# An expert loop whose rings are all two steps long

**Profile.** One profiled execution on the slowest core, in us unless ns is written; L12 is line 12 of the kernel. 1 busy time (PEld: TensorE's weight loads), 2 busy tenths in 40 slices (PEclk: granted clock), 3 DMA queues, 4 the chain that ended last, 5 costly groups with the idle time before them and its releaser, 6 DMA issues.

```text
span 220.6 us, 4103 instructions
## 1 busy us (share of the span) xinstructions
PE 200.3 (91%) x1177; PEld 153.6 (70%) x1177; DVE 156.9 (71%) x422; ACT 102.5 (46%) x228; POOL 158.7 (72%) x169
## 2 busy tenths in 40 slices
PE   7899989998697979999999999999999999799820
PEld 6655565554355444436799999999999999699500
DVE  5999899959995974565688788786544555677740
ACT  2339798523303473355455444554445544444110
POOL 8316757777777777677777777777777777777783
PEclk9969999999999999999999999999999999999985
DMA  5999199911479997411113433343333467937487
GB/s 161 364 397 404 26 196 213 244 54 56 103 168 254 241 244 186 139 40 54 54 56 102 128 106 116 103 115 114 115 105 90 127 180 207 297 107 253 176 267 244
DMA packets 26377, 36.42 MB, mean 165 GB/s; under 512 B 5138, under 2 KB 21394, under 8 KB 26098
## 3 DMA queue, kind: packets, MB, share of 16 engines
q1 hardware_dynamic: 20708, 22.85, 35.6%
q0 software_dynamic: 5104, 12.79, 20.0%
q10 hardware_dynamic: 544, 0.52, 0.7%
HBM read 21.79 MB, written 14.35 MB: 164 GB/s over the span
## 4 chain that ended last, share of the span: by engine, by line
PE 45%; DMA 20%; issue 11%; POOL 10%; DVE 8%; ACT 4%; POOLq 0%; SPq 0%; DVEq 0%
DMA ydram<-fw 17%; POOL ydram L478 10%; PE PS L1089 8%; PE PS L1068 6%; PE PS L1069 5%; PE PS L1224 4%; PE PS L1255 4%; PE PS L1037 3%; PE PS L1056 3%; PE PS L1078 2%; PE PS L1077 2%; PE PS L1240 2%; PE PS L1095 2%; DMA fw<-xslot 2%; PE PS L1209 1%
## 5 line engine op out<-in xcount | busy, mean ns | idle before, releaser
L478 POOL DMA_INDIRECT ydram<-fw x79 | 78.1, 989 | 24.1 <-issue 16.5
L468 POOL DMA_INDIRECT xslot<-XR,idx x64 | 65.2, 1019 | 23.9 <-issue 18.3
L1255 PE MATMUL PS<-w2b,sS 89*128 (+1 forms) x316 | 42.0, 275 | 1.0 <-DVE fw L811 1.0
L991 ACT ACTIVATE prod<-PS 128x352 f32<-128x352 f32 (+1 forms) x40 | 18.4, 460 | 48.0 <-PE PS L1224 46.8
L1255 PEld LDWEIGHTS PS<-w2b,sS 89*128 89x128 f32 (+1 forms) x316 | 38.4, 191 | 1.4 <-issue 1.4
L805 DVE TENSOR_TENSOR sS<-prod,PS 128x352 f32<-128x352 f32 (+1 forms) x40 | 20.7, 516 | 22.0 <-ACT prod L991 22.0
L1224 PE MATMUL PS<-w13h,rxh 128*128 x79 | 29.2, 370 | 0.0
L1224 PE MATMUL PS<-w13l,rxh 128*128 x79 | 25.5, 323 | 0.0
L1224 PE MATMUL PS<-w13h,rxl 128*128 x79 | 25.5, 322 | 0.0
L999 ACT ACTIVATE sS<-PS 88x512 f32<-88x512 f32 (+1 forms) x40 | 23.5, 588 | 1.1 <-PE PS L1240 0.6
L1240 PE MATMUL PS<-kc,sS 128*88 128x128 f32 x158 | 23.8, 273 | 0.0
(11 more groups left out here) (149 smaller groups left out, 320.8 us busy)
## 6 DMA issues: line engine op xcount, KB each, us to landing
fw<-xslot SPq DMA_DIRECT2D x79, 72.0 KB, 1.9
fw<-wdram SPq DMA_DIRECT2D x1, 2816.0 KB, 9.8
fw<-in_w POOLq DMA_DIRECT2D x1, 2816.0 KB, 17.5
X<-in_x SPq DMA_DIRECT2D x8, 256.0 KB, 5.3
XR<-ydram SPq DMA_DIRECT2D x4, 512.0 KB, 4.4
w2b<-in_w SPq DMA_DIRECT2D x1, 1536.0 KB, 12.0
xnT<-ydram SPq DMA_DIRECT2D x3, 512.0 KB, 4.9
out<-X SPq DMA_DIRECT2D x5, 256.0 KB, 4.2
```

The lines of the kernel that those rows point to most:

```text
L468: pool.indirect_dma_start(xslot, bass.IndirectOffsetOnAxis(ap=idx[:, k, t:t + 1], axis=0), XR[:, t, :], None).then_inc(d_sc[k][h][q], 16)
L478: pool.indirect_dma_start(ydram, bass.IndirectOffsetOnAxis(ap=RX[:, v, TOK:TOK + 1].bitcast(I32), axis=0), yb[:, v, :], None).then_inc(d_y ...
L991: act.activation(sg[:, q:q + w, :], ups(p, 0, F), ACT.Silu).then_inc(r_sg, 1)
L1255: ins = pe.matmul(PS[:, DN_BANK, i * P:(i + 1) * P], raT[0:n, b, (2 * i + k) * P:(2 * i + k + 1) * P], w2b[0:n, k * P:NE * F2][:, bass.ds( ...
```

**Starting point.**

- three runs: 222.89, 225.03, 227.5 us (median 225.03)
- profiled execution: 222.59 us, span 220.6 us
- busy, share of the span: PE 91%, DVE 71%, ACT 46%, GpSimd 72%
- 79 scatters of results, L478, GpSimd: mean 989 ns
- 64 scatters of rows, L468, GpSimd: mean 1019 ns
- ACT: high part L985, silu L991, copy of the second transposes L999: mean 375, 460, 588 ns
- DVE: multiply L805, low part L798, scaling L811: mean 516, 415, 421 ns
- PE waiting for loaded rows, 120 to 205 us: 1.1 us in 2 waits

**Task.**

```python
xn = _layernorm(x)
# per token, xf = xn.reshape(-1, 128)
scores = softmax(xf @ gate_w + gate_b); top_vals, top_idx = top_k(scores, 2)
h = xf @ w1[e] + b1[e]                 # 128 -> 176, for each chosen expert e
g = xf @ w3[e] + b3[e]
y += weight * ((silu(h) * g) @ w2[e] + b2[e])
z = silu(xf @ sw1 + sb1) * (xf @ sw3 + sb3) @ sw2 + sb2   # dense, for every token
x = x + attention(xn) + y + z
```

**Patch.** The turned rows of pair p + 2 move into columns 352 to 479 of the two banks that hold the up products of pair p; only those of the first two pairs use other banks. Both second transposes and down products get two banks in turn. Second transposes are now of pair p - 2 (from p - 1) and down products of pair p - 4 (from p - 2), so the loop has 44 steps where it had 42. PE's order in a step becomes ups, turned rows, down products, second transposes, and one signal covers the ups and the turned rows. ACT makes the high part ahead of silu. The products before the second transposes have three pairs of buffers (from two). The additions of fetched results on DVE move two steps later.

```diff
@@ -38,7 +38,7 @@
 EHELD = 8
 NP = (NS + 1) // 2
 UP_BANK = (0, 2)
-X_BANK, AT_BANK, DN_BANK = (2, 5, 5, 5, 5, 6), 7, 4
+X_COL, AT_BANK, DN_BANK = F2, (5, 7), (6, 4)
 ROW = P + 16
 TOK, CWT = P + 1, P + 2
 RS = N // P + 1
@@ -56,7 +56,7 @@
 LOOP_ADDS = (0, 1, 2, 3, 4)
 TAIL_PE = 5
 TAIL_DVE = (6, 7, 8)
-ADD_AT = tuple(range(64, 84))
+ADD_AT = tuple(range(68, 88))
 COVER = tuple((2 * t * P + NE * (P - 1)) // P for t in DONE)
 FETCH = {67: (0,), 69: (1,), 71: (2,), 73: (3,)}
 FINAL = {6: 3, 7: 4, 8: 5}
@@ -207,7 +207,7 @@
         RX = fw[:, 0:UN * ROW].rearrange("p (u r) -> p u r", r=ROW)
         prod_w = prod[:].rearrange("p b w -> p (b w)")
         sg = prod_w[:, 2 * P:2 * P + 4 * F].rearrange("p (b w) -> p b w", b=4)
-        ra = sS[:, 0].rearrange("p c w -> p (c w)")[:, 0:4 * F].rearrange("p (b w) -> p b w", b=4)
+        ra = sS[:, 0].rearrange("p c w -> p (c w)")[:, 0:6 * F].rearrange("p (b w) -> p b w", b=6)
         yb = fw[:, UN * ROW:UN * (ROW + P)].rearrange("p (u e) -> p u e", e=P)
         turned = sS[:, 1].rearrange("p c w -> p (c w)")[:, 0:8 * P]
         raT = turned[0:FH + 1].rearrange("p (b w) -> p b w", b=2)
@@ -259,7 +259,7 @@
 
         def steps(run, between={}):
 
-            for p in range(-1, NP + 2):
+            for p in range(NP + 4):
                 if p in between:
                     between[p]()
                 run(p)
@@ -277,7 +277,9 @@
 
         def x_bank(p):
 
-            return PS[:, X_BANK[p if p < 4 else 4 + p % 2], 0:width(p) * P]
+            if p < 2:
+                return PS[:, AT_BANK[p], 0:2 * P].rearrange("p (b e) -> p b e", e=P)
+            return PS[:, UP_BANK[p % 2]:UP_BANK[p % 2] + width(p), X_COL:X_COL + P]
 
         def z_bank(g):
             return 5 if g < 2 else 4 if g < NG - 1 else 6
@@ -794,21 +796,19 @@
 
             def low(p):
                 q, w = 2 * (p % 2), width(p)
-                dve.wait_ge(r_xh, p + 1)
-                dve.tensor_tensor(rxl[:, q:q + w, :].rearrange("p b e -> p (b e)"), x_bank(p),
-                                  rxh[:, q:q + w, :].rearrange("p b e -> p (b e)").bitcast(F32), ALU.subtract).then_inc(r_xl, 1)
+                dve.tensor_tensor(rxl[:, q:q + w, :], x_bank(p), rxh[:, q:q + w, :].bitcast(F32), ALU.subtract).then_inc(r_xl, 1)
 
             def run(p):
                 if has(p):
-                    q, w = 2 * (p % 2), width(p)
+                    q, k, w = 2 * (p % 2), 2 * (p % 3), width(p)
                     dve.wait_ge(r_sg, p + 1)
-                    dve.tensor_tensor(ra[:, q:q + w, :], sg[:, q:q + w, :], ups(p, F, F2), ALU.mult).then_inc(r_a, 1)
+                    dve.tensor_tensor(ra[:, k:k + w, :], sg[:, q:q + w, :], ups(p, F, F2), ALU.mult).then_inc(r_a, 1)
                 if has(p + 2):
                     low(p + 2)
-                if has(p - 2):
-                    w, v = width(p - 2), 2 * (p - 2) % UN
-                    dve.wait_ge(r_dn, p - 1)
-                    dve.tensor_tensor(yb[:, v:v + w, :], PS[:, DN_BANK, 0:w * P].rearrange("p (b e) -> p b e", e=P),
+                if has(p - 4):
+                    w, v = width(p - 4), 2 * (p - 4) % UN
+                    dve.wait_ge(r_dn, p - 3)
+                    dve.tensor_tensor(yb[:, v:v + w, :], PS[:, DN_BANK[p % 2], 0:w * P].rearrange("p (b e) -> p b e", e=P),
                                       RX[:, v:v + w, CWT:CWT + 1].to_broadcast([P, w, P]), ALU.mult).then_inc(r_y, 1)
 
             def dense_six():
@@ -826,8 +826,10 @@
                     dve.wait_ge(d_yl[i], 16)
                 dve.tensor_tensor(o, rows, o, ALU.add).then_inc(s_l2 if k else s_l1, 1)
 
-            low(0)
-            for p in range(-1, NP + 2):
+            for p in range(2):
+                dve.wait_ge(r_xh, p + 1)
+                low(p)
+            for p in range(NP + 4):
                 if p == 0:
                     dve.wait_ge(s_z, NG - 1)
                 if p == 1:
@@ -981,24 +983,25 @@
 
             def upper(p):
                 q, w = 2 * (p % 2), width(p)
-                act.wait_ge(r_tp, p + 1)
-                act.activation(rxh[:, q:q + w, :].rearrange("p b e -> p (b e)"), x_bank(p), ACT.Copy).then_inc(r_xh, 1)
+                return act.activation(rxh[:, q:q + w, :], x_bank(p), ACT.Copy)
 
             def run(p):
                 if has(p):
                     q, w = 2 * (p % 2), width(p)
                     act.wait_ge(r_up, p + 1)
+                    if has(p + 2):
+                        upper(p + 2)
                     act.activation(sg[:, q:q + w, :], ups(p, 0, F), ACT.Silu).then_inc(r_sg, 1)
-                if has(p + 2):
-                    upper(p + 2)
-                if has(p - 1):
-                    b, w = (p - 1) % 2, width(p - 1)
-                    act.wait_ge(r_at, p)
-                    if p == 1:
+                if has(p - 2):
+                    b, w = p % 2, width(p - 2)
+                    act.wait_ge(r_at, p - 1)
+                    if p == 2:
                         act.wait_ge(k_r1, 1)
-                    act.activation(raT[0:FH, b, 0:2 * w * P], PS[0:FH, AT_BANK, 0:2 * w * P], ACT.Copy).then_inc(r_att, 1)
-
-            upper(0)
+                    act.activation(raT[0:FH, b, 0:2 * w * P], PS[0:FH, AT_BANK[b], 0:2 * w * P], ACT.Copy).then_inc(r_att, 1)
+
+            for p in range(2):
+                act.wait_ge(r_tp, p + 1)
+                upper(p).then_inc(r_xh, 1)
             steps(run, {0: lambda: z_copy(6), 1: lambda: z_copy(7)})
             c, w = TAIL[TAIL_PE]
             act.wait_ge(r_f, 1)
@@ -1200,14 +1203,11 @@
                 return value[j]
 
             def turn_rows(p):
-                if 2 <= p <= 4:
-                    pe.wait_ge(r_xl, p)
                 v = 2 * p
                 pe.wait_ge(d_rx[v % UN // 2], 32 * (v // UN) + 16 * width(p))
                 for i in range(width(p)):
-                    j = v + i
-                    ins = pe.transpose(x_bank(p)[:, i * P:(i + 1) * P], RX[:, j % UN, 1:P + 1], ident)
-                ins.then_inc(r_tp, 1)
+                    ins = pe.transpose(x_bank(p)[:, i, :], RX[:, (v + i) % UN, 1:P + 1], ident)
+                return ins
 
             def run(p):
                 if has(p):
@@ -1223,38 +1223,33 @@
                         for k, (x, w) in enumerate(((rxh, w13h), (rxl, w13h), (rxh, w13l))):
                             ins = pe.matmul(PS[:, UP_BANK[p % 2] + i, 0:F2], x[:, q + i, :], w[:, bass.ds(e, F2)],
                                             start=(k == 0), stop=(k == 2))
-                    ins.then_inc(r_up, 1)
                     if has(p + 1) and p % 2:
                         read_experts(p + 1)
-                if has(p + 2):
-                    turn_rows(p + 2)
-                if has(p - 1):
-                    q = 2 * ((p - 1) % 2)
-                    pe.wait_ge(r_a, p)
-                    if p == 1:
-                        pe.wait_ge(s_pr, NG)
-                    else:
-                        pe.wait_ge(r_att, p - 1)
-                    for i in range(width(p - 1)):
+                    if has(p + 2):
+                        ins = turn_rows(p + 2)
+                    ins.then_inc(r_up, 1)
+                if has(p - 4):
+                    b = p % 2
+                    pe.wait_ge(r_att, p - 3)
+                    if p == 4:
+                        pe.wait_ge(s_za, NG)
+                    if p > 5:
+                        pe.wait_ge(r_y, p - 5)
+                    for i in range(width(p - 4)):
+                        e = value.pop(2 * (p - 4) + i)
                         for k in range(2):
-                            ins = pe.transpose(PS[0:FH, AT_BANK, (2 * i + k) * P:(2 * i + k + 1) * P],
+                            n = FH + 1 - k
+                            ins = pe.matmul(PS[:, DN_BANK[b], i * P:(i + 1) * P], raT[0:n, b, (2 * i + k) * P:(2 * i + k + 1) * P],
+                                            w2b[0:n, k * P:NE * F2][:, bass.ds(e, P)], start=(k == 0), stop=(k == 1))
+                    ins.then_inc(r_dn, 1)
+                if has(p - 2):
+                    q = 2 * ((p - 2) % 3)
+                    pe.wait_ge(r_a, p - 1)
+                    for i in range(width(p - 2)):
+                        for k in range(2):
+                            ins = pe.transpose(PS[0:FH, AT_BANK[p % 2], (2 * i + k) * P:(2 * i + k + 1) * P],
                                                ra[:, q + i, k * FH:(k + 1) * FH], ident)
                     ins.then_inc(r_at, 1)
-                if has(p - 2):
-                    b = p % 2
-                    if not has(p - 1):
-                        pe.wait_ge(r_att, p - 1)
-                    if p == 2:
-                        pe.wait_ge(s_za, NG)
-                    if p > 2:
-                        pe.wait_ge(r_y, p - 2)
-                    for i in range(width(p - 2)):
-                        e = value.pop(2 * (p - 2) + i)
-                        for k in range(2):
-                            n = FH + 1 - k
```

(7 more changed lines are left out.)

**Outcome.** Change in run time: +2.7%.

| | before | changed |
|---|---|---|
| median of 10 runs of each | 225.75 us | 229.52 us |
| lowest | 222.34 us | 228.59 us |
| ratio of the undisturbed runs | | 1.0266 (95% interval 1.0212 to 1.032) |
| profiled execution, time and span | 222.59 and 220.6 us | 232.6 and 230.7 us |
| second profiled execution | 224.09 and 222.1 us | 230.23 and 228.3 us |

The change costs 2.7%, about 6 us. The first profiled execution of the changed kernel came to the expert loop 4.6 us later than that of the kernel before (first up product of PE at 106.76 against 102.13 us); so its times are compared as distances within the loop, and a second one was taken.

The account below looks back on a forecast made before the run. GpSimd's stream of 79 scatters was taken to bound the end. 225.0 us plus 0.4 for the late start and 1.5 for late idle time gave about 227; predicted 226.8 us, 80% range 223.8 to 230.8.

Parts of the forecast that it names:

- GpSimd sets the end, and the change can't shorten its stream: Expert loop: GpSimd's gapless scatters, 2.54 us a pair, decide the end; no scatter is removed, so the stream can't shorten.
- The stream starts 0.3 to 0.5 us late: Loop start: first pair scaled 4.0 us later (2.5 from up products, 1.5 from ACT and DVE), against 3.73 us of waiting.
- The step that failed: After the start: PE runs ahead only as far as the 20 row buffers let it, with rows needed two steps sooner.
- just room until the large fetches: Middle of the loop: the 20 row buffers, freed by landed scatters, were claimed to leave just room.
- The late term: Late, among the large fetches: slow loads, with GpSimd's backlog at 1 to 2 us, leave it idle for 1 to 2 us.
- The rival that each step of depth costs its share: Follow-up with down products of p - 3: later start or longer end, half the loss, ratio 1.012 to 1.018; no chance given.
- the feared wait of some tenths in every step: Buffer, load, turn, down product, scatter loop doesn't close in four steps; GpSimd waits every step, about 232 us; no separate chance.
- Nothing to gain in the steady loop: Whole loop: a gain would need a faster scatter, which nothing brings; chance 0.04 of faster by over 2%.

**Why the prediction forecast too little.**

**The cause of the loss.** In the changed kernel GpSimd, whose 79 scatters of results follow each other without a gap in the kernel before, stood idle for 5.8 and 6.4 us in two traces, and the kernel lost 2.7%, about 6 us. It stood idle since the down products of pair p - 4 now come behind the turned rows of pair p + 2: in PE's order, nothing of pair p - 4 can be scattered before the rows six pairs further on are loaded (four pairs before). With the new layout kept and only the distance put back to four, the time was 224.33 against 224.35 us and the gaps were gone. With a distance of five they were gone too (ratio 1.005, interval 0.998 to 1.012). The traces add up to the loss: from PE's first up product to the first scatter of results 14.3 us where it was 13.6, from there to the last scatter 5.1 us more in the mean of two traces each, and from the last scatter to the end 4.2 us in the mean of both, together 5.8 us.

**GpSimd sets the end, and the change can't shorten its stream: right.** Both traces of before have 100.9 and 100.5 us between the first and the last scatter; those of the changed kernel have 105.5 and 106.2.

**The stream starts 0.3 to 0.5 us late: near in size, by luck.** The prediction had the first pair scaled 4.0 us later, 0.3 more than the 3.7 us that it had waited for GpSimd. From PE's first up product to the end of that scaling it took 12.8 us where it had taken 9.9, so the delay was 2.9 us, and 1.5 us of slack were left (scaled by 119.57, scattered at 121.05). The start hangs on the scatters of rows, as before, and these came 0.7 us later: one of them waited 1.24 us for DVE where it had waited 0.74, since DVE's first multiply stands ahead of that work and came 0.5 us later, behind ACT's silu, which now waits for the turned rows and their high part; and the last of them took 1.17 us where it had taken 0.96.

**The step that failed, a term that was left out: 3.7 us early.** The prediction took the row buffers' ring for the only thing that holds up rows, and wrote that there was just room until the large fetches. But the first 20 buffers have a wait of their own. Slots 17 to 19 are loaded only when all scatters of rows have landed. In the kernel before SyncE began with slot 17 at 117.93, and the rows of slots 16 and 17 were turned at 119.90, 4.2 us after GpSimd began with the results; PE came there at its own pace and found them loaded. In the second trace of before it waited 0.76 us for them and turned them 5.1 us after. In the changed kernel PE was ready for them 1.3 us after GpSimd's first scatter of results, waited 2.60 us, and turned them 3.9 us after (124.99 against 121.05). GpSimd's start and these loads both hang on the last scatter of rows: the load of slot 17 began 1.9 to 3.1 us after that start in the four traces of the two kernels. What differs is who stands behind them. Before, it was pair 4, whose first scatter is due 8 × 1.27 = 10.2 us after the first of all; in the changed kernel it is pair 2, due after 5.1 us and ready after 6.4. So the gap was in the kernel's order, to be had from the code and the trace of before: pair 8's rows at 4.2 us, a scaling done 2.2 us behind (122.07), a scatter due at 5.1 us.

After that wait PE's clock was at 0.50 for some 2 us, which made most of the second gap of 2.1 us; in a trace of the changed kernel with 28 row buffers in place of 20 the clock stayed at 1.00 after a like wait of 2.67 us, and the second gap was 0.5 us. The Trainium skill's page "TensorE: Matmul & The Clock Gate", Part 1 on the clock gate, says that the throttled state is the default and that activity releases it. The traces agree as far as the fall goes: PE was nearly idle, and then stood at 0.50. That a wait of 2.56, 2.60 or 2.94 us was followed by the fall and one of 2.67 us was not, they show only as a fact.

**The late term: right in kind, small in size.** The prediction gave the whole idle time as 1 to 2 us, behind slower loads among the large fetches. The late gaps alone were 2.1 and 2.3 us. With eight more row buffers they went away and the median was 225.67 us, 1.3 us over before; so the ring of buffers is what lets a slow load through to GpSimd. The early wait has its part in it too. In two traces of before, results stood ready 5.6 and 4.1 us ahead of their scatter when the late waits came, and PE's waits of at most 0.9 us never reached GpSimd. In the changed kernel the added depth and the early wait had used that backlog up; with PE's step of 2.51 us beside GpSimd's 2.54 us a pair it grew back slowly and stood at 1.1 us.

**The split between early and late stays open.** In the traces of the changed kernel the early gaps are the larger part. But the kernel with 28 row buffers, which keeps an early wait and had early gaps of 4.0 and 2.2 us in two traces, lost only 0.6% in the timed runs (interval 0.2 to 1.0%, 0.4 to 2.3 us). Its traces come to the upper end of that: the start 0.7 us later, 2.6 us more from the first to the last scatter, 1.1 us less from there to the end, 2.2 us together. So more of the 6 us went away with the buffers than the late gaps hold, and no trace shows how large the early gaps are in the executions that were only timed.

**The rival that each step of depth costs its share: wrong**, and so was the feared wait of some tenths in every step. Between the early and the late gaps GpSimd ran 49 scatters without one in the first trace and with a single one of 0.5 us in the second. With one step of depth less there was no gap at all.

**Nothing to gain in the steady loop.** PE's step took 2.51 us before and after, and in the steady steps the traces show no wait of PE for a bank, ACT or DVE. With the new layout and the old distance the ratio was 0.9976 (0.9934 to 1.0017): the wider rings had no wait of PE to take away. The added depth used up the backlog of GpSimd that had covered two real waits.

**What to carry to other kernels.**

A deeper pipeline puts more steps between the arrival of new inputs and the delivery of old results in one in-order engine. When the engine behind it is the fuller one, list each wait for inputs, the start-up ones too, and ask which result now stands behind it and when that is due; a wait that cost nothing becomes a gap as soon as that result is due sooner. Deepen a ring only where the trace shows a wait for that ring, and count how much backlog of the limiting engine the new order uses up.

**What the runs showed that I had not expected.**

A GpSimd that ran dry lost more than the lateness of its data. From the end of the scaling to the start of the scatter it took 0.28 us at the first gap (127.41 to 127.69, and in three other traces with that gap), but 0.82 to 0.84 us at the later ones (131.55 to 132.37, 196.30 to 197.12, 199.94 to 200.78). Where PE's clock stayed at 1.00 after its wait, this was the whole second gap of 0.5 us. From the seventh scatter on the program has a wait for an earlier landing and a signal between the wait for the scaling and the scatter; that these are the 0.5 us was not tried. In a stream without gaps the 0.30 us between scatters is the same before and after the seventh.

And PE's clock may fall or not after the same wait of 2.6 to 2.9 us, which moved the following step between 2.52 and some 4.1 us.
